# Attention softmax: half of the heads' maxima are subtracted on GpSimd, and ScalarE takes one exponential over four heads

## The chip, the cores and the metric

The kernel runs on one core of one Trainium2 chip. The metric is the device time of one execution in microseconds (us). Three executions of the kernel before took 1132.85, 1136.95 and 1137.94 us (median 1136.95). The execution that was profiled took 1129.16 us.

## The reference, cut to what matters

64 sequences of 128 tokens go through a token embedding, one attention layer with a residual, and one gated feed-forward layer with a residual. The change lies in the softmax of the attention, which has 8 heads:

```
dots = einsum('bhid,bhjd->bhij', q, k) * SCALE
attn = softmax(dots + bias[None], axis=-1)
out  = einsum('bhij,bhjd->bhid', attn, v)
```

For one sequence the logits are 8 heads of 128 queries by 128 keys. In the kernel a query is a partition and a head is 128 columns, so one sequence has a tile of 128 partitions by 1024 columns. The maximum of each head and query is subtracted ahead of the exponential; the division by the sum comes after the product with the values.

## The kernel before, in words

The program has three parts: a preparation, the attention, and the feed-forward layer. The attention takes one sequence per step, called a slot here; four sequences are a group, and slot 0 to slot 3 are the four steps of a group. `grouped` (L490) lays out the slots: the first two groups unrolled, twelve groups in a hardware loop, the last ones unrolled. The engines' order of work is written by hand, one `slot` function for each engine; each engine runs its own list in order and waits on semaphores where it needs another's result. The work is pipelined by sequence: in the slot of sequence n the engines also work on n-1, n-2 and n-3.

TensorE's slot (L584): scores of n (L595); transposes of the normalised output of n-2 (L603), which wait for VectorE (`o_normed`); a unit of the next group's preparation; transposes of the exponentials of n-1 (L614), which wait for ScalarE (`exped`); a second unit; the output projection of n-2 (L623); then the products with the values of n-1 (L637) in two halves, with a third unit of preparation between them. The units in slot 1 begin with the transposes of the split normalised input (L538), those in slot 0 are the values (L565).

ScalarE's slot (L742): eight exponentials of n-1 (L749), one for each head of 128 columns, in place in `lg`, each with that head's negated maximum in `row_max` as a bias per partition; the high half of the output of n-2 (L754); a copy of a TensorE unit; the copy of the transposed exponentials (L760); the copies of the other TensorE units (such as L691); and a deviation for the second layer norm (L767).

VectorE's slot (L909): the residual sum of n-3 (L917), the reciprocals and the normalised output of n-2 (L922, L929, which signal `o_normed`), statistics (L932), the bias added to the scores of n (L937), the low half of the output of n-2 (L941), and the negated maximum over each head of n (L945, which signals `maxed`). In slot 0 VectorE then normalises the next group's embeddings (L899, L904, L906) and splits those of the group after (L873, L875). Of these L899, L906 and L875 read two tensors from SBUF; L937, L941, L917 and L929 read one from PSUM and one from SBUF; L904 and L873 are a cast and a scaling with one input.

GpSimd's slot (L840): in slot 0 three small operations on the next group's variance (L803, L805, L809) and the addition of the output bias to the next group's residual (`add_bias`, L828, 128 by 1024); in slots 1 to 3 a copy of row numbers (L817) and the gathers of the embedding rows (L822); in slot 3 two small operations on a variance (L836, L838). In the kernel before, GpSimd does not wait for `maxed`.

The lines of the two engines that the change touches:

```
for q in range(H):
    last = act.activation(lg[:, b, q, :], lg[:, b, q, :], ACT.Exp, bias=row_max[:, b, q:q + 1])
last.then_inc(exped, 1)
```

```
if s == 0 and is_seq(n + GS):
    rstd_of_h(g + 1)
if s == 0 and is_seq(n + GS):
    add_bias(g + 1)
```

Of the kernel before, what the change touches and what calls it, by code (L numbers as in the profile page):

```python
# [5 lines left out]
ALU = mybir.AluOpType  # L6
ACT = mybir.ActivationFunctionType
# [9 lines left out]
P = 128  # L17
# [8 lines left out]
H = 8  # L26
HP = H // 2
# [342 lines left out]
def is_seq(n):  # L370

    return not isinstance(n, int) or 0 <= n < NSEQ


def wait(eng, sem, value):

    if not isinstance(value, int) or value > 0:
        eng.wait_ge(sem, value)


def attention(nc, t, a, emb, h2):
# [5 lines left out]
    with ExitStack() as ctx:  # L387
        def sb(name, shape, dt):
            return ctx.enter_context(nc.sbuf_tensor(name, shape, dt))

        def sem(name):
            return ctx.enter_context(nc.semaphore(name))
# [15 lines left out]
        lg = sb("lg", [P, 2, H, P], F32)  # L408
        row_max = sb("row_max", [P, 2, H], F32)
# [25 lines left out]
        scores = sem("scores")  # L435
        biased = sem("biased")
        maxed = sem("maxed")
        exped = sem("exped")
        p_turned = sem("p_turned")
        p_copied = sem("p_copied")  # L440
# [43 lines left out]
        def before(g, k):  # L484

            if not isinstance(g, int):
                return g * UNITS + (len(units_of(-2)) + len(units_of(-1)) + k)
            return sum(len(units_of(e)) for e in range(-2, g)) + units_of(g).index(k)
# [195 lines left out]
        @block.scalar  # L684
        def _(act):
            def unit(g, k):
                act.wait_ge(front_done, before(g, k) + 1)

            def copy_raw(G):
                unit(G - 2, RAW)  # L690
                act.copy(eT_hl[:, :], ps_f[:, RAW % 2, 0:GT // 2].bitcast(F16)).then_inc(front_read, 1)  # L691

            def copy_h(G, k):
                if k == H0:

                    wait(act, residual, G)
                    wait(act, stats1, G * 2)
                unit(G - 2, k)
                act.mul(h_res[:, 2 * (k - H0):2 * (k - H0) + 2, :], ps_f[:, k % 2, :].rearrange("p (s f) -> p s f", f=DM),
                        a["h_scale"][:, 0:1]).then_inc(front_read, 1)  # L700

            def copy_normal_split(G):
                unit(G - 1, NORMAL_SPLIT)
                act.copy(xT_hl[:, :], ps_f[:, NORMAL_SPLIT % 2, 0:GT // 2].bitcast(F16)).then_inc(front_read, 1)

            def copy_normal_whole(G, par):
                unit(G - 1, NORMAL_WHOLE)

                wait(act, scores, (G - 1) * GS)
                act.mul(xT[:, par, :], ps_f[:, NORMAL_WHOLE % 2, :], 1.0 / SC_X).then_inc(front_read, 1)  # L710

            def copy_queries(G, par, pair):
                k = Q0 + pair
                unit(G - 1, k)
                act.mul(qT[:, par, pair, :], ps_f[:, k % 2, :], 1.0 / (SC_X * SC_G)).then_inc(front_read, 1)

            def copy_values(G, par, k):
                if k == V0:

                    wait(act, mixed, (G - 1) * GS)  # L720
                unit(G, k)
                act.mul(v_aug[:, par, 2 * k:2 * k + 2, :, 0:DV].rearrange("p s h d -> p (s h) d"),
                        ps_f[:, k % 2, :].rearrange("p (h d) -> p h d", d=DV),
                        1.0 / (SC_X * SC_V)).then_inc(front_read, 1)

            def front_units(g, s, par):

                nxt, raw = is_seq((g + 1) * GS), is_seq((g + 2) * GS)
                if s == 0 and is_seq(g * GS):
                    return [None, lambda: copy_values(g, par, V0), lambda: copy_values(g, par, V1)]  # L730
                if s == 1 and nxt:
                    return [lambda: copy_normal_split(g + 1), lambda: copy_normal_whole(g + 1, 1 - par)] + (
                        [lambda: copy_raw(g + 2)] if raw else [])
                if s == 2 and nxt:
                    return ([lambda: copy_h(g + 2, H0), lambda: copy_h(g + 2, H1)] if raw else [None]) + [
                        lambda: copy_queries(g + 1, 1 - par, 0)]
                if s == 3 and nxt:
                    return [lambda: copy_queries(g + 1, 1 - par, 1), lambda: copy_queries(g + 1, 1 - par, 2),
                            lambda: copy_queries(g + 1, 1 - par, 3)]
                return []  # L740

            def slot(g, s, par):  # L742
                n = g * GS + s
                front = front_units(g, s, par)
                if is_seq(n - 1):
                    b = (s + 1) % 2
                    act.wait_ge(maxed, n)
                    for q in range(H):
                        last = act.activation(lg[:, b, q, :], lg[:, b, q, :], ACT.Exp, bias=row_max[:, b, q:q + 1])  # L749
                    last.then_inc(exped, 1)  # L750
                if is_seq(n - 2):
                    act.wait_ge(o_turned, n - 1)
                    wait(act, projected, n - 3)
                    act.mul(oT_hl[:, s % 2, 0, :], ps_y[:, 0:DM], SC_O).then_inc(o_high, 1)  # L754
                if front and front[0]:
                    front[0]()
                if is_seq(n - 1):
                    act.wait_ge(p_turned, n)
                    wait(act, mixed, n - 2)
                    act.copy(pT[:, b, :, :].rearrange("p (u q) j -> p u (q j)", u=2), ps_p[:, :, :]).then_inc(p_copied, 1)  # L760
                for unit_read in front[1:]:
                    unit_read()
                if is_seq(n - 4):

                    act.wait_ge(aggr2, n - 3)
                    wait(act, dev_maxed, n - 5)
                    act.activation(dev[:, s % 2, :], h2[:, n - 4, :], ACT.Identity, bias=mv2[:, s % GS, 0:1],  # L767
                                   scale=-1.0).then_inc(dev_done, 1)

            def front0():  # L770
                copy_raw(0)
                high_weights(0)
                high_weights(1)
                copy_h(0, H0)
                copy_h(0, H1)
                high_weights(2)
                copy_normal_split(0)
                copy_normal_whole(0, 0)
                for pair in range(HP):
                    copy_queries(0, 0, pair)  # L780
                copy_raw(1)
                for n in range(3, 6):
                    high_weights(n)
                copy_h(1, H0)
                copy_h(1, H1)
                for n in range(6, 9):
                    high_weights(n)

            def high_weights(n):

                act.wait_ge(ffw_turned, n + 1)
                act.activation(transposed(t, n // 3, n % 3, 0), ps_p[:, n % 2, :], ACT.Copy, scale=SC_W).then_inc(ffw_high, 1)

            grouped(act, front0, slot)

        @block.gpsimd
        def _(pool):
            pool.memset(v_aug[:, :, :, :, DV:DV + 1].rearrange("p b s h u -> p (b s h u)"), 1.0).then_inc(ones_set, 1)

            def rstd_of_h(G):  # L800

                pool.wait_ge(stats1, G * 2 + 2)
                pool.tensor_tensor(var1[:, :], mv1[:, :, 1], a["eps"][:, :], ALU.add).then_inc(rstd_step, 1)  # L803
                pool.wait_ge(rstd_step, G * 3 + 1)
                pool.tensor_tensor(rstd1[:, :], var1[:, :], a["minus_half"][:, :], ALU.pow).then_inc(rstd_step, 1)  # L805
                pool.wait_ge(rstd_step, G * 3 + 2)

                wait(pool, x_split, G * 3)
                pool.tensor_tensor(rs1[:, :], rstd1[:, :], a["x_scale"][:, 0:1].to_broadcast([P, GS]), ALU.mult).then_inc(rstd_step, 1)  # L809
# [30 lines left out]
            def slot(g, s, par):  # L840
                n = g * GS + s
                if s == 0 and is_seq(n + GS):
                    rstd_of_h(g + 1)
                if s == 0 and is_seq(n + GS):
                    add_bias(g + 1)
                if is_seq(n + 3 * GS):

                    if s == 1:
                        copy_row_numbers(g + 3, 1 - par)
                        gather(1 - par, 0)  # L850
                        gather(1 - par, 1)
                    if s > 1:
                        gather(1 - par, s)
                if s == 3 and is_seq(n - 4):
                    rstd_of_h2(g - 1)
# [797 lines left out]
```

## Time and profile before

| | |
|---|---|
| Three executions | 1132.85, 1136.95, 1137.94 us |
| Profiled execution | 1129.16 us, span 1127.4 us |
| TensorE (PE) busy | 961.0 us, 85% of the span |
| VectorE (DVE) busy | 838.6 us, 74% |
| ScalarE (ACT) busy | 718.2 us, 64% |
| GpSimd (POOL) busy | 203.7 us, 18% |
| Attention slots | from about 60 to 520 us of the span |

Times in the profile are us from the start of the span. A row of the timeline has the start, the time taken, the engine, the line, the operation, output and inputs, how many instructions were merged, and in square brackets the idle time of the engine ahead of it with what ended it. PEld is TensorE's weight load, which overlaps its matmuls. PEclk is the granted clock of TensorE as a share of full speed (2.4 GHz); its lower level is 0.5 (1.2 GHz).

### The profile page before, as it was taken

How to read it: one execution, taken by the hardware profiler on the slowest of the kernel's cores; microseconds unless marked ns; L12 is line 12 of the kernel's file. 1: busy time of each engine (PE TensorE's matmuls, PEld its weight loads, DVE VectorE, ACT ScalarE, POOL GpSimd, SP SyncE). 2: the span in 40 equal slices, each digit the busy share in tenths (PEclk: the TensorE clock that was granted, in tenths of full speed). 3: DMA queues.
4: the chain of work that ended last, by engine and by line, in shares of the span. 5: the costliest groups of instructions: out<-in, count | busy, mean ns of one | idle time of the engine just before them, and what ended most of it. 6: DMA issues, size and time to landing. Idle time of an engine off the chain costs nothing.

```text
span 1127.4 us, 20072 instructions
## 1 busy us (share of the span) xinstructions
PE 961.0 (85%) x6751; PEld 658.0 (58%) x6751; DVE 838.6 (74%) x1324; ACT 718.2 (64%) x1146; POOL 203.7 (18%) x227
## 2 busy tenths in 40 slices
PE   4578888888888888883898889699996999779998
PEld 4367777777777777772444444244442444368887
DVE  4767777777777777773456655699996999968885
ACT  1367777777777777772333443688886999834342
POOL 4423333333333331100000000233330000000000
PEclk9689999999999999996899999899998999979999
DMA  6000000000000000002644435578874555557672
GB/s 216 6 6 6 6 6 5 5 5 5 5 5 5 5 6 2 1 2 101 281 168 167 164 148 203 192 271 285 284 255 155 195 195 202 201 213 244 223 246 79
DMA packets 43496, 134.29 MB, mean 119 GB/s; under 512 B 5120, under 2 KB 16704, under 8 KB 42816
## 3 DMA queue, kind: packets, MB, share of 16 engines
q1 hardware_dynamic: 40976, 131.45, 32.4%
q0 software_dynamic: 2048, 2.10, 0.8%
q8 instruction: 24, 0.39, 0.1%
q10 hardware_dynamic: 432, 0.22, 0.1%
q14 instruction: 16, 0.13, 0.0%
HBM read 65.59 MB, written 68.16 MB: 119 GB/s over the span
## 4 chain that ended last, share of the span: by engine, by line
PE 25%; DMA 7%; ACT 6%; issue 6%; DVE 4%; POOL 2%; DVEq 1%; SPq 1%; ACTq 0%; POOLq 0%
PE ps_c L1627 12%; PE ps_c L1276 11%; DMA work<-gate_scratch 6%; POOL work L1379 2%; ACT big L1302 2%; DVE work L1391 2%; PE ps_x L1243 2%; ACT work L1335 2%; ACT work L1338 1%; DVE big L1420 1%; ACT wgate_hl L1341 1%; DVEq L1391 1%; DMA xq_hl<-h_scratch 1%; SPq L1188 1%; DVE xq_hl L1485 0%
## 5 line engine op out<-in xcount | busy, mean ns | idle before, releaser
L1627 PE MATMUL ps_c<-xq_hl,wup_hl 128*128 (+1 forms) x1152 | 257.4, 385 | 24.3 <-DVE amax L1415 14.0
L1627 PEld LDWEIGHTS ps_c<-xq_hl,wup_hl 128*128 128x128 f16 x1152 | 112.2, 99 | 169.3 <-issue 29.2
L749 ACT ACTIVATE lg<-lg,row_max 128x128 f32<-128x128 f32 x512 | 155.8, 389 | 0.4 <-DVE row_max L945 0.3
L1276 PE MATMUL ps_c<-wdown_hl,work 128*128 128x256 f16 x1152 | 128.3, 276 | 15.8 <-DVE work L1492 15.8
L637 PEld LDWEIGHTS ps_o<-v_aug,pT 128*128 128x128 f32 x1024 | 126.2, 192 | 23.4 <-ACT pT L760 13.0
L637 PE MATMUL ps_o<-v_aug,pT 128*128 128x33 f32 x1024 | 131.0, 274 | 2.8 <-issue 0.5
L1276 PEld LDWEIGHTS ps_c<-wdown_hl,work 128*128 128x128 f16 x1152 | 113.7, 99 | 30.6 <-issue 16.2
L1627 PE MATMUL ps_c<-xq_hl,wgate_hl 128*128 (+1 forms) x576 | 129.0, 384 | 2.3 <-DVE xq_hl L1400 2.3
L614 PE MATMUL ps_probs<-ident,lg 128*128 128x128 f32 x512 | 74.1, 291 | 50.2 <-ACT lg L749 50.2
L1408 DVE TENSOR_REDUCE amax<-big 128x1536 f32 (+1 forms) x32 | 56.1, 1753 | 66.6 <-ACT big L1302 66.6
L1302 ACT COPY big<-ps_c 128x1536 f32<-128x1536 f32 x32 | 46.0, 1439 | 89.9 <-PE ps_c L1627 89.9
L1348 ACT CAST work<-xq_hl 128x1536 f16<-128x1536 int16 x32 | 47.1, 1472 | 83.7 <-DVE xq_hl L1485 83.7
L614 PEld LDWEIGHTS ps_probs<-ident,lg 128*128 128x128 f32 x512 | 58.7, 147 | 67.9 <-ACT lg L749 67.9
L1627 PEld LDWEIGHTS ps_c<-xq_hl,wgate_hl 128*128 128x128 f16 x576 | 56.7, 99 | 68.6 <-issue 2.7
L760 ACT COPY pT<-ps_probs 128x1024 f32<-128x1024 f32 x64 | 64.8, 1012 | 40.0 <-PE ps_probs L614 40.0
L937 DVE TENSOR_TENSOR lg<-ps_scores,pos_bias 128x1024 f32<-128x1024 f32 x64 | 78.2, 1222 | 5.1 <-PE ps_scores L595 2.6
L945 DVE TENSOR_REDUCE row_max<-lg 128x8 f32<-128x1024 f32 x64 | 77.4, 1209 | 0.1
L595 PE MATMUL ps_scores<-xT,qT 64*128 64x128 f32 x1024 | 75.3, 287 | 1.4 <-DVE wdown_hl L1003 1.4
L595 PEld LDWEIGHTS ps_scores<-xT,qT 64*128 64x128 f32 x1024 | 63.0, 190 | 4.6 <-DVE wdown_hl L1003 1.6
L1314 ACT ACTIVATE work<-big,s_gate 128x1536 f32 (+1 forms) x32 | 50.4, 1575 | 22.9 <-POOL work L1379 20.1
L1379 POOL TENSOR_SCALAR work<-work 128x1536 uint16<-128x1536 f32 x32 | 47.0, 1470 | 99.4 <-DVE big L1420 48.6
L1427 DVE CUSTOM_DVE_ANT_0 wgate_hl<-wgate_hl,work,acc_p 128x1536 int16<-128x1536 int16 x31 | 56.4, 1819 | 8.1 <-POOL work L1379 8.0
(181 smaller groups left out, 1547.4 us busy)
## 6 DMA issues: line engine op xcount, KB each, us to landing
gate_scratch<-big SPq DMA_DIRECT2D x32, 768.0 KB, 3.2
work<-gate_scratch SPq DMA_DIRECT2D x32, 768.0 KB, 4.4
level_scratch<-work SPq DMA_DIRECT2D x32, 384.0 KB, 2.5
work<-level_scratch SPq DMA_DIRECT2D x32, 384.0 KB, 3.3
qu_scratch<-work SPq DMA_DIRECT2D x32, 384.0 KB, 2.5
xq_hl<-qu_scratch SPq DMA_DIRECT2D x16, 768.0 KB, 5.6
h_scratch<-big SPq DMA_DIRECT2D x4, 2048.0 KB, 15.0
xq_hl<-h_scratch SPq DMA_DIRECT2D x16, 512.0 KB, 6.3
```

What stands on the lines that cost most here:

```text
L595: last = pe.matmul(ps_s[:, parity, pair * P:(pair + 1) * P], qT[r, par, pair, s * P:(s + 1) * P], xT[r, par, s * P:(s + 1) * P], start=Tru ...
L614: last = pe.transpose(ps_p[:, q // HP, q % HP * P:(q % HP + 1) * P], lg[:, b, q, :], t["ident32"][:, :])
L637: last = pe.matmul(ps_o[:, h * (DV + 1):(h + 1) * (DV + 1)], pT[:, b, q, :], v_aug[:, par if s else 1 - par, (s - 1) % GS, h, :], start=Tr ...
L749: last = act.activation(lg[:, b, q, :], lg[:, b, q, :], ACT.Exp, bias=row_max[:, b, q:q + 1])
L760: act.copy(pT[:, b, :, :].rearrange("p (u q) j -> p u (q j)", u=2), ps_p[:, :, :]).then_inc(p_copied, 1)
L937: dve.tensor_tensor(lg[:, b, :, :].rearrange("p (u q) j -> p u (q j)", u=2), ps_s[:, :, :], a["bias"][:, :, :, :].rearrange("p u q j -> p ...
L945: dve.tensor_reduce(row_max[:, b, :], lg[:, b, :, :], AX_X, ALU.max, negate=True).then_inc(maxed, 1)
L1276: last = pe.matmul(ps_c[b % 2][:, s // 2, s % 2 * DM:(s % 2 + 1) * DM], o_hl[:, b % 2, xh, k * GT + s * P:k * GT + (s + 1) * P], t["wdown" ...
L1302: act.copy(staged[:, slot, :], banks(ch)).then_inc(g_copied, 1)
L1379: pool.tensor_scalar(lv[:, ch, :], sig, 65536.0, 1.0, ALU.mult, ALU.mult).then_inc(levelled, 1)
L1427: dve.tensor_tensor_reduce(mag[:, ch, :], mag[:, ch, :], lv[:, ch, :], 1.0, 0.0 if first(m) else acc_p[:, 1 - ch:2 - ch], ALU.mult, ALU.ma ...
L1627: last = pe.matmul(ps[:, f, :], w[:, wh, k, cols], xq[:, xh, k, tok], start=i == 0, stop=i == len(terms) - 1)
```

## The change

ScalarE keeps the exponentials with bias for heads 0 to 3 of the tile (512 columns). For heads 4 to 7 GpSimd adds the negated maximum to the logits in place, in one operation of 512 columns with the maxima broadcast over the 128 keys, and ScalarE then takes one exponential of 512 columns without a bias. GpSimd's addition waits for `maxed` in every slot and stands behind the small variance operations and ahead of `add_bias`; ScalarE waits for the new semaphore `shifted` between its fourth exponential and the large one.

```diff
@@ semaphores of attention
         maxed = sem("maxed")
+        shifted = sem("shifted")
         exped = sem("exped")
@@ ScalarE, slot
                     act.wait_ge(maxed, n)
-                    for q in range(H):
-                        last = act.activation(lg[:, b, q, :], lg[:, b, q, :], ACT.Exp, bias=row_max[:, b, q:q + 1])
-                    last.then_inc(exped, 1)
+                    for q in range(HP):
+                        act.activation(lg[:, b, q, :], lg[:, b, q, :], ACT.Exp, bias=row_max[:, b, q:q + 1])
+                    act.wait_ge(shifted, n)
+                    act.activation(lg[:, b, HP:H, :], lg[:, b, HP:H, :], ACT.Exp).then_inc(exped, 1)
@@ GpSimd, slot
                 if s == 0 and is_seq(n + GS):
                     rstd_of_h(g + 1)
+                if is_seq(n):
+                    pool.wait_ge(maxed, n + 1)
+                    pool.tensor_tensor(lg[:, s % 2, HP:H, :], lg[:, s % 2, HP:H, :],
+                                       row_max[:, s % 2, HP:H].unsqueeze(2).to_broadcast([P, HP, P]),
+                                       ALU.add).then_inc(shifted, 1)
                 if s == 0 and is_seq(n + GS):
                     add_bias(g + 1)
```

## Rows read from the trace of the kernel before

**Rows 1.** Busy time of each engine in a stretch of the attention (windows).

```profile
core 0: us, PE busy (x) PEld busy (x) DVE busy (x) ACT busy (x) POOL busy (x), PEclk, DMA share, GB/s
120.00:400.00 280.00, 245.64 (x2251) 207.41 (x2252) 215.66 (x504) 216.60 (x541) 90.45 (x108) 0.99 0.02 5
```

**Rows 2.** The page's costliest groups: busy, mean ns of one, idle before and its releaser.

```profile
L749 ACT ACTIVATE lg<-lg,row_max 128x128 f32<-128x128 f32 x512 | 155.8, 389 | 0.4 <-DVE row_max L945 0.3
...
L614 PE MATMUL ps_probs<-ident,lg 128*128 128x128 f32 x512 | 74.1, 291 | 50.2 <-ACT lg L749 50.2
```

**Rows 3.** Timeline, ScalarE and TensorE, from slot 1 to slot 2 of one group.

```profile
206.78 2.43 ACT L749 ACTIVATE lg<-lg,row_max 128x128 f32<-128x128 f32 x8
...
209.27 1.09 PE L614 MATMUL ps_probs<-ident,lg 128*128 128x128 f32 x8 [0.92 <-ACT lg L749]
...
210.40 1.01 ACT L760 COPY pT<-ps_probs 128x1024 f32<-128x1024 f32 x1 [0.45 <-PE ps_probs L614]
...
211.51 1.05 PE L637 MATMUL ps_o<-v_aug,pT 128*128 128x33 f32 x8
...
212.82 0.59 ACT L691 COPY eT_hl<-ps_front 128x512 f16<-128x512 f16 x1 [0.91 <-PE ps_front L518]
...
213.30 0.51 ACT L767 ACTIVATE dev<-big,mv 128x256 f32 x1
...
213.71 2.43 ACT L749 ACTIVATE lg<-lg,row_max 128x128 f32<-128x128 f32 x8
...
216.20 1.09 PE L614 MATMUL ps_probs<-ident,lg 128*128 128x128 f32 x8 [0.65 <-ACT lg L749]
```

**Rows 4.** Groups by shape: a ScalarE operation from SBUF to SBUF without a per-partition operand.

```profile
L1319 ACT ACTIVATE wgate_hl<-big 128x1536 int16 x28 | 41.1, 1467 | 0.0
```

**Rows 5.** Groups by shape: GpSimd additions, 1024 columns and 4 columns.

```profile
L828 POOL TENSOR_TENSOR big<-h_res,bout_row 128x1024 f32 x10 | 23.6, 2361 | 0.2
...
L803 POOL TENSOR_TENSOR var<-mv,eps 128x4 f32<-128x4 f32 x14 | 2.8, 199 | 104.7 <-DVE mv L891 104.7
```

**Rows 6.** Timeline, VectorE and TensorE, from the maximum of slot 0 into slot 1.

```profile
202.66 1.21 DVE L945 TENSOR_REDUCE row_max<-lg 128x8 f32<-128x1024 f32 x1
...
203.78 0.68 DVE L899 TENSOR_TENSOR x_dup<-emb_rows,rs 128x512 f32<-128x512 f32 x1
...
204.83 0.42 DVE L906 TENSOR_TENSOR x_hl<-x_dup,x_hl 128x256 f16<-128x256 f32 x1
...
206.60 1.16 PE L595 MATMUL ps_scores<-xT,qT 64*128 64x128 f32 x16
...
206.87 0.20 DVE L922 RECIPROCAL inv_sum<-ps_o 128x8 f32<-128x8 f32 x1
...
207.16 0.42 DVE L929 TENSOR_TENSOR o_s<-ps_o,inv_sum 128x256 f32<-128x256 f32 x1
...
207.69 0.44 PE L603 MATMUL ps_y<-ident,o_s 128*128 128x128 f32 x2
```

**Rows 7.** Timeline, VectorE and GpSimd, ahead of the first slot.

```profile
36.09 1.73 DVE L354 TENSOR_TENSOR big<-big,inv_steps 128x1536 int16<-128x1536 f32 x1
36.26 1.62 POOL L803 TENSOR_TENSOR var<-mv,eps 128x4 f32<-128x4 f32 x1 [7.21 <-DVE mv L891]
...
39.25 2.34 POOL L828 TENSOR_TENSOR big<-h_res,bout_row 128x1024 f32<-128x1024 f32 x1
39.33 2.81 DVE L899 TENSOR_TENSOR x_dup<-emb_rows,rs 128x512 f32<-128x512 f32 x1 [1.51 <-POOL rs L809]
```

**Rows 8.** Timeline, TensorE: slot 0 of two groups, from scores to scores.

```profile
199.42 1.16 PE L595 MATMUL ps_scores<-xT,qT 64*128 64x128 f32 x16
...
202.07 1.09 PE L614 MATMUL ps_probs<-ident,lg 128*128 128x128 f32 x8 [1.12 <-ACT lg L749]
...
341.31 1.16 PE L595 MATMUL ps_scores<-xT,qT 64*128 64x128 f32 x16
...
343.97 1.97 PE L614 MATMUL ps_probs<-ident,lg 128*128 128x128 f32 x8 [1.12 <-ACT lg L749]
...
349.74 1.16 PE L595 MATMUL ps_scores<-xT,qT 64*128 64x128 f32 x16
```

**Rows 9.** Windows: granted clock behind the second of these pauses.

```profile
345.00:348.00 3.00, 3.00 (x20) 2.48 (x18) 2.90 (x7) 1.51 (x2) 0.45 (x1) 0.62 0.00 0
```

## The prediction

> **What bounds the kernel now.** I read the windows first, to see the attention by itself. Over 280 us of it TensorE is busy for 246, VectorE for 216, ScalarE for 217 and GpSimd for 90 [rows 1]: nobody is full, so the order of the waits decides. The page's groups say where TensorE stands: 50.2 us ahead of the transposes L614, all released by the exponentials L749 [rows 2]. The timeline shows the ring that this closes [rows 3]. Exponentials start at 206.78; L614 starts at 209.27, 2.49 us later; the copy L760 follows at 210.40, the products L637 at 211.51; between their halves TensorE makes a unit that ScalarE copies (L691), then comes L767, and the next exponentials start at 213.71. Each step waits for the one ahead, so a shorter exponential stage shortens the slot, until TensorE's own order or VectorE is late. TensorE's slack is its idle time ahead of L614: 1.12 us in slot 0 [rows 8], 0.92 in slot 1, 0.65 in slot 2 [rows 3].
>
> **ScalarE's part.** Eight exponentials take 2.43 us at 0.389 each, so they follow each other every (2.43 - 0.389)/7 = 0.292 us [rows 2, 3]. Four take 4 x 0.292 = 1.17 until the next one can start. The large one has no bias, and no row shows 512 columns of it from SBUF. A pass of 1536 columns without a per-partition operand takes 1.467 us [rows 4]. From below: with L760's 1.01 us for 1024 columns [rows 3] the slope is 0.457/512 = 0.89 ns, and 512 columns cost 1.467 - 1024 x 0.00089 = 0.55. From above: on the line from L749's 128 columns with a bias (0.389) to those 1536 the slope is 0.77 ns, and 512 cost 0.389 + 384 x 0.00077 = 0.68. I take the middle, 0.61. The new stage lasts 1.17 + 0.61 = 1.78, a gain of 0.65 us a slot (0.58 to 0.71). It fits into the slack of slots 0, 1 and 2, 0.65 being exactly slot 2's; slot 3 looks like slot 2. Without anything else that is 2.6 us a group.
>
> **GpSimd's addition itself.** 1024 columns cost 2.361 us and 4 cost 0.199 [rows 5]: 2.12 ns a column, so 512 cost 1.28 us. The maxima's broadcast repeats one element, which no row shows; from below half of L828 (1.18), from above all of it (2.36). The addition can start when L945 ends. For the sequence of slot 0 the maximum ends at 203.87 [rows 6] and its exponentials start at 206.78 [rows 3], the large one 1.17 later: 4.1 us of room, for an addition that takes 1.28 and may first stand 0.6 behind L899. So the new wait of ScalarE costs nothing, even at 2.36. GpSimd's load rises by 4 x 1.28 = 5.1 us a group, on 90.45 in 280 us, about 9 in a group of some 28 [rows 1]: still half idle. Queued behind the addition are the gathers and the row numbers; the last gather leaves in slot 3, a slot ahead of its reader, so I cost them at nothing. The variance operations of slot 3 and 0 stand behind one addition and one gather and are due at L899 a slot later: nothing.
>
> **What GpSimd's addition does to VectorE.** This is where I expect the cost. In slot 0, right behind the maximum, VectorE runs L899, L904, L906, L873, L875 [rows 6]. Before, `add_bias` was done by then: it began with the variance operations, ahead of the maximum. Now it stands behind an addition that waits for the maximum, so both run beside these five. The trace shows what such pairs do [rows 7]: L803, normally 0.199 [rows 5], lasted 1.62 beside VectorE's two-input L354 and ended 0.06 after it; L899, normally 0.68 [rows 6], lasted 2.81 when L828 had started 0.08 ahead of it, and ended 0.55 after that. The later one stood still until the earlier was done, having had 0.13 of its own time.
>
> L899 starts 0.09 ahead of the maximum's end and goes first. GpSimd's addition has been issued when L899 ends, while L904 waits for L899's semaphore; so it is next and takes 1.28 - 0.13 = 1.15. L904 runs; then `add_bias`, issued by then, takes 2.36 - 0.13 = 2.23 ahead of L906. The sum, 3.38, less 0.34 in which VectorE would have run anyway (L904 and the first part of L906), is a delay of K = 3.04 us. Bounds: 0 (VectorE keeps its turn), 1.15 (only the addition), 3.6 (no overlap at all).
>
> The Trainium skill (SBUF — State Buffer, Who interferes with whom) states that the two engines share a port pair, that whichever issues first holds it for a whole instruction, and that issue order decides who blocks. By that rule the delay is this K; were VectorE's whole chain counted as issued first, the sum would be the first rival's.
>
> Behind these five, in VectorE's order, stand L917, L922 and L929, and L929 releases TensorE's L603 with 207.69 - 207.58 = 0.11 to spare [rows 6]. L603 and all of slot 1 behind it is late by K, less the slack that slot 1 keeps: 0.92 - 0.65 = 0.27 [rows 3]. A group so changes by -2.60 + 3.04 - 0.27 = +0.17 us. Thirteen full groups: +2. The ends (the first group, the last two) lose some gains and have one delay fewer; I take them as zero, within 3 us.
>
> The Trainium skill (GPSIMD Engine Reference, Elementwise — side-by-side cycle accounting) gives 4497 ns for a two-input addition of 2048 columns. A quarter of it, an estimate by that page, is 1.12 us for the shift instead of 1.28, and the sum would be 2 us lower.
>
> **What TensorE's clock does.** L603's delay leaves TensorE idle for about 3.0 us in slot 1 once per group, from the end of the scores (1.16 after L595) to L603 (1.09 after it now, K later). In the trace the granted clock fell after much shorter pauses: four times in the attention (at 67, 344, 402 and 460 us), after 1.12 to 1.25 us; the window behind one shows 0.62, mostly the lower level of 1.2 GHz [rows 9]. L614 then took 1.97 instead of 1.09, and the slot 349.74 - 341.31 = 8.43 instead of 206.60 - 199.42 = 7.18: 1.25 us [rows 8]. A pause of 1.12 mostly passed without that, as at 202.07; one of 3 us is nowhere in these slots. Ends: no fall (0) or fifteen (one a group), 18.8 us. Nearest are the rows with the longest pauses, and those are the ones that fell, so I take fifteen. Three of the old falls, in slot 0, lose their cause, since that pause shrinks to about 0.5: -3.8. Together +15.
>
> **The sum.** +2 + 15 = +17 us on the profiled execution's 1129.16 (1127.4 of span and 1.8 around it): 1146. The median shown lies 7.8 us above the profiled execution; on that footing the change gives 1136.95 + 17 = 1154.
>
> **The rivals.**
> *VectorE keeps its turn* (faster): the five run through, from L899 to L875, and GpSimd waits. For: L899 does start first, and no row shows an operation of either engine queued behind a pair already in dispute. Against: a semaphore stands between L899 and L904, and GpSimd is waiting by then. Then only the gains remain: some 57 slots with a full wait x 0.65 = -37, and the falls vanish (-4): 1096. It turns where the delay is under about 2.9 us a group. Chance 0.12.
> *Only the addition delays VectorE* (faster): `add_bias` comes late enough. K = 1.15, a group -2.60 + 1.15 - 0.27 = -1.72, thirteen -22; the pause is about as now: 1115. Chance 0.10.
> *The delay comes, the clock stays up* (same): +2 - 4 = 1135, give or take 6 for the ends of the gain and of K. For: the pause lies alone among dense work. Against: rows 8. Chance 0.20.
> *The addition is much slower* (slower): at 2.36 us K rises by 1.1, fifteen times, +16: 1170. Chance 0.06.
> *The gain is not there* (slower): ScalarE's large pass at 0.68 or late for its wait; a gain of 0.55 makes a group 0.4 us worse, +6 in all: 1160, inside the forecast's range. Chance 0.02.
>
> **How the numbers follow.** The forecast, delay and falling clock, has 0.50; its own range is 1143 to 1166 (falls that cost half as much, or K at 3.4). The whole range reaches down through the third rival to the second, 1114, and up to 1166; left out are the first rival and most of the slowest. What a measurement of this kernel can tell from no change is about 0.5%, 5.7 us. Faster: 0.12 + 0.10 + 0.03 of the third; same: 0.13 of it and 0.02 of the forecast; slower: the rest.
>
> **What would show it.** Right: L899 normal and L904 or L906 in slot 0 stretched by 1 to 2 us beside L828; L603 in slot 1 waiting about 3 us for L929; L614 at 1.97 in slot 1; the wait ahead of L614 in slots 0, 2, 3 shorter by 0.65; no wait of ScalarE for GpSimd. Wrong: L906 at 0.42; GpSimd's addition stretched instead; a wait for `shifted`; a granted clock of 1.00 in slot 1.

## The result and the profile after

Four executions of the changed kernel took 1154.93 to 1157.3 us, with a median of 1155.58. The kernel before, run beside it, took 1137.45 us (four executions, 1132.85 to 1139.24). The ratio is 1.0184 (95% interval 1.0155 to 1.0214): the change makes the kernel 18 us slower. The profiled execution took 1157.3 us, with a span of 1155.5.

The windows view of the changed kernel over the same 280 us as [rows 1] comes first. Its columns are the core and the stretch, its length, the busy time and count of each engine, the granted clock of TensorE, the DMA share and GB/s.

```profile
120.00:400.00 280.00, 249.49 (x2089) 214.24 (x2088) 225.91 (x465) 179.29 (x391) 124.93 (x138) 0.89 0.02 5
```

ScalarE is busy for 179 us instead of 217, in part because fewer slots pass in these 280 us: its part of the change works. TensorE gets through fewer matmuls in the same time, and its granted clock, which was 0.99, is 0.89. Both halves of the answer are in this one line: an engine that was relieved, and a clock that fell.

The page's groups give the new instructions; behind the bar are the total, the mean ns of one, and the idle time ahead with what ended it.

```profile
L848 POOL TENSOR_TENSOR lg<-lg,row_max 128x512 f32<-128x512 f32 x64 | 72.2, 1128 | 255.0 <-DVE row_max L952 255.0
...
L615 PE MATMUL ps_probs<-ident,lg 128*128 128x128 f32 x512 | 81.2, 310 | 8.2 <-ACT lg L752 7.2
```

The transposes of the exponentials (L614 before, L615 now) stood idle for 50.2 us waiting for ScalarE [rows 2]; that is 7.2 now. The waits from 60 to 500 us of the span show what took its place (in each row the waiting engine and line, the releaser, total us, how often, the longest):

```profile
PE ps_y L604 <- DVE o_s L936: 37.0, 14, 2.8
...
PE ps_probs L615 <- ACT lg L752: 6.2, 13, 0.5
...
ACT lg L752 <- POOL lg L848: 0.2, 1, 0.2
```

TensorE waits 14 times, up to 2.8 us each, for VectorE's normalised output (L929 before, L936 now). ScalarE waits for GpSimd's addition once, for 0.2 us. The timeline of one group from slot 0 into slot 2 shows where the long wait comes from:

```profile
209.27 1.16 PE L596 MATMUL ps_scores<-xT,qT 64*128 64x128 f32 x16
...
209.43 1.26 ACT L750 ACTIVATE lg<-lg,row_max 128x128 f32<-128x128 f32 x4
...
210.60 0.62 ACT L752 ACTIVATE lg<-lg 128x512 f32<-128x512 f32 x1
...
211.27 1.09 PE L615 MATMUL ps_probs<-ident,lg 128*128 128x128 f32 x8 [0.47 <-ACT lg L752]
...
213.07 0.68 DVE L906 TENSOR_TENSOR x_dup<-emb_rows,rs 128x512 f32<-128x512 f32 x1
213.23 1.42 POOL L848 TENSOR_TENSOR lg<-lg,row_max 128x512 f32<-128x512 f32 x1 [1.33 <-DVE row_max L952]
...
213.79 1.01 DVE L911 CAST x_hl<-x_dup 128x256 f16<-128x256 f32 x1
...
214.61 2.40 POOL L830 TENSOR_TENSOR big<-h_res,bout_row 128x1024 f32 x1
...
214.83 2.46 DVE L913 TENSOR_TENSOR x_hl<-x_dup,x_hl 128x256 f16<-128x256 f32 x1
...
215.79 1.16 PE L596 MATMUL ps_scores<-xT,qT 64*128 64x128 f32 x16
...
219.19 0.42 DVE L936 TENSOR_TENSOR o_s<-ps_o,inv_sum 128x256 f32<-128x256 f32 x1
...
219.67 0.69 PE L604 MATMUL ps_y<-ident,o_s 128*128 128x128 f32 x2 [2.72 <-DVE o_s L936]
...
220.58 1.91 PE L615 MATMUL ps_probs<-ident,lg 128*128 128x128 f32 x8
...
222.61 1.04 POOL L848 TENSOR_TENSOR lg<-lg,row_max 128x512 f32<-128x512 f32 x1 [5.60 <-DVE row_max L952]
...
227.00 1.16 PE L596 MATMUL ps_scores<-xT,qT 64*128 64x128 f32 x16
```

Read it in three steps. *The gain:* from the first exponential (209.43) to the end of the large one (211.22) are 1.79 us, and slot 0 lasts 215.79 - 209.27 = 6.52 us where it lasted 7.18 [rows 8]. *The port:* L906 (L899 before) takes its normal 0.68. The shift L848 was issued 0.16 after it and ends at 214.65, so it needs 0.90 more once L906 is done. The cast L911, normally 0.29, ends 0.15 after the shift. `add_bias` (L830) starts 0.04 before the shift ends, and L913 (L906 before), normally 0.42 [rows 6], ends 0.28 after `add_bias`. VectorE has lost 0.72 + 2.04 = 2.76 us. *The pause:* L604 of slot 1 waits 2.72 us, and when TensorE resumes it is at the lower clock: L604 takes 0.69 instead of 0.44, L615 takes 1.91 instead of 1.09. The slot lasts 227.00 - 215.79 = 11.21 us instead of 6.98.

The windows of TensorE in two slots 1, for TensorE alone (stretch, length, busy time and count, granted clock, DMA share, GB/s), show that the fall isn't equally long everywhere:

```profile
310.80:320.80 10.00, 7.25 (x63) 0.83 0.00 0
215.80:227.00 11.20, 8.48 (x61) 0.70 0.01 3
```

From score to score the groups in the hardware loop have slots of 6.53, 9.8 to 12.4, 6.42 (8.24 once) and 6.50 us, where they had 7.18 (8.4 to 8.5 in two groups), 6.98, 7.07 and 7.15. From the first scores to the last the attention takes 528.38 - 58.98 = 469.4 us; before it was 504.72 - 60.60 = 444.1. Slot 1 takes back more than the other three save: 25.3 us in all, of the 28 us that lie between the two profiled executions (1129.16 and 1157.3).

### The profile page after: what moved, and what is told of

It reads as the page before. It is cut to its first block, busy times and chain, and to the rows that moved or that the text cites. A ratio compares the mean times of both kernels' runs of the same rounds, so it can differ in the third digit from the quotient of the medians.

```text
span 1155.5 us, 19984 instructions
## 1 busy us (share of the span) xinstructions
PE 986.5 (85%) x6751; PEld 685.2 (59%) x6751; DVE 879.5 (76%) x1324; ACT 680.8 (59%) x954; POOL 273.4 (24%) x291
## 4 chain that ended last, share of the span: by engine, by line
PE 24%; DMA 7%; ACT 6%; issue 6%; DVE 4%; POOL 2%; DVEq 1%; SPq 1%; ACTq 0%; POOLq 0%
PE ps_c L1634 12%; PE ps_c L1283 11%; DMA work<-gate_scratch 6%; POOL work L1386 2%; ACT big L1309 2%; DVE work L1398 2%; PE ps_x L1250 2%; ACT work L1342 1%; ACT work L1345 1%; DVE big L1427 1%; ACT wgate_hl L1348 1%; DVEq L1398 1%; DMA xq_hl<-h_scratch 1%; SPq L1195 0%; DVE xq_hl L1492 0%
## 5 line engine op out<-in xcount | busy, mean ns | idle before, releaser
L638 PEld LDWEIGHTS ps_o<-v_aug,pT 128*128 128x128 f32 x1024 | 134.4, 202 | 21.4 <-ACT pT L762 14.0
L638 PE MATMUL ps_o<-v_aug,pT 128*128 128x33 f32 x1024 | 137.7, 281 | 2.2 <-issue 0.5
L848 POOL TENSOR_TENSOR lg<-lg,row_max 128x512 f32<-128x512 f32 x64 | 72.2, 1128 | 255.0 <-DVE row_max L952 255.0
L615 PE MATMUL ps_probs<-ident,lg 128*128 128x128 f32 x512 | 81.2, 310 | 8.2 <-ACT lg L752 7.2
L750 ACT ACTIVATE lg<-lg,row_max 128x128 f32<-128x128 f32 x256 | 81.1, 390 | 0.2
L615 PEld LDWEIGHTS ps_probs<-ident,lg 128*128 128x128 f32 x512 | 66.1, 160 | 22.6 <-ACT lg L752 22.4
L596 PE MATMUL ps_scores<-xT,qT 64*128 64x128 f32 x1024 | 78.0, 294 | 1.4 <-DVE wdown_hl L1010 1.4
L952 DVE TENSOR_REDUCE row_max<-lg 128x8 f32<-128x1024 f32 x64 | 77.3, 1208 | 0.1
L596 PEld LDWEIGHTS ps_scores<-xT,qT 64*128 64x128 f32 x1024 | 65.4, 196 | 4.9 <-DVE wdown_hl L1010 1.6
```

Source lines behind the costliest of these rows:

```text
L596: last = pe.matmul(ps_s[:, parity, pair * P:(pair + 1) * P], qT[r, par, pair, s * P:(s + 1) * P], xT[r, par, s * P:(s + 1) * P], start=Tru ...
L615: last = pe.transpose(ps_p[:, q // HP, q % HP * P:(q % HP + 1) * P], lg[:, b, q, :], t["ident32"][:, :])
L638: last = pe.matmul(ps_o[:, h * (DV + 1):(h + 1) * (DV + 1)], pT[:, b, q, :], v_aug[:, par if s else 1 - par, (s - 1) % GS, h, :], start=Tr ...
L848: pool.tensor_tensor(lg[:, s % 2, HP:H, :], lg[:, s % 2, HP:H, :], row_max[:, s % 2, HP:H].unsqueeze(2).to_broadcast([P, HP, P]), ALU.add) ...
L952: dve.tensor_reduce(row_max[:, b, :], lg[:, b, :, :], AX_X, ALU.max, negate=True).then_inc(maxed, 1)
```

## The experiments

The theory was the prediction's: a gain of 0.65 us in each slot, a delay of VectorE in slot 0 by GpSimd's two additions, and a clock that falls in the pause which that delay makes. The rivals were that the pause alone costs the time (the clock being an accompaniment), that only one of the two additions matters, and that the gain is smaller than thought. Experiments 1 to 4 stand against a kernel before of 1131.28 us (1130.31 to 1134.4), 5 to 7 against one of 1134.66 (1128.61 to 1140.84). All edits are to the changed kernel.

**1. The gain alone.** GpSimd's addition and its semaphore are gone, and the large exponential has scale 0: the kernel leaves out that part of the softmax for heads 4 to 7.

```
-                    act.wait_ge(shifted, n)
-                    act.activation(lg[:, b, HP:H, :], lg[:, b, HP:H, :], ACT.Exp).then_inc(exped, 1)
+                    act.activation(lg[:, b, HP:H, :], lg[:, b, HP:H, :], ACT.Exp, scale=0.0).then_inc(exped, 1)
...
-                if is_seq(n):
-                    pool.wait_ge(maxed, n + 1)
-                    pool.tensor_tensor(lg[:, s % 2, HP:H, :], ...).then_inc(shifted, 1)
```

> Leaves out GpSimd's addition and its semaphore; the large exponential has scale 0, so for heads 4 to 7 every probability is equal (that part of the softmax is left out). Theory (the delay is VectorE's, the gain of 0.65 us a slot is real): slots of 6.5, 6.3, 6.4 and 6.5 us, the casts L911 at 0.29 and L913 at 0.42, no fall of the clock in slot 1; about 1097 us. Rival (the shorter exponential stage is not worth anything, something else paces the slot): 1130 us or more, slots of 7.0 us.

Measured: 1086.23 us (1085.11 to 1088.27), ratio 0.9589 (0.9567 to 0.9612), or -45 us. The slots of a group last 6.53, 6.33, 6.42 and 6.50 us: 25.78 instead of 28.38, exactly the 2.60 that the prediction gave for the gain alone. The time is 11 us under the expected 1097: the kernel before is 6 us faster in this series than beside the changed kernel, and the other 5 stay open. The timeline of slot 0 into slot 1:

```profile
187.77 2.37 POOL L828 TENSOR_TENSOR big<-h_res,bout_row 128x1024 f32 x1
...
190.27 0.68 DVE L899 TENSOR_TENSOR x_dup<-emb_rows,rs 128x512 f32<-128x512 f32 x1
...
190.99 0.29 DVE L904 CAST x_hl<-x_dup 128x256 f16<-128x256 f32 x1
191.31 0.42 DVE L906 TENSOR_TENSOR x_hl<-x_dup,x_hl 128x256 f16<-128x256 f32 x1
...
195.01 1.09 PE L614 MATMUL ps_probs<-ident,lg 128*128 128x128 f32 x8 [0.23 <-ACT lg L750]
```

`add_bias` is done before VectorE's pairs begin, each of these takes its normal time, and L614 runs at the full clock. The gain is real, and the whole of the loss comes with the addition, by itself or by what waits behind it.

**2. The delay alone.** The eight biased exponentials stay; the addition writes to a tile that nobody reads, and ScalarE still waits for it.

```
-                    act.activation(lg[:, b, HP:H, :], lg[:, b, HP:H, :], ACT.Exp).then_inc(exped, 1)
+                    for q in range(HP, H):
+                        last = act.activation(lg[:, b, q, :], lg[:, b, q, :], ACT.Exp, bias=row_max[:, b, q:q + 1])
+                    last.then_inc(exped, 1)
...
-                    pool.tensor_tensor(lg[:, s % 2, HP:H, :], ...
+                    pool.tensor_tensor(spare[:, s % 2, :, :], ...
```

> The eight exponentials with bias as in the kernel before; GpSimd's addition runs in the same place but into a spare tile that nobody reads, and ScalarE waits for it ahead of the fifth exponential. Theory: VectorE's L911 and L913 stretched as in the changed kernel, slots 0, 2 and 3 as before (7.2, 7.1, 7.1), slot 1 of 6.98 + 2.8 - 0.9 = 8.9 us plus 1.0 to 2.3 for the clock; 43 to 62 us over the kernel before, 1180 to 1199 us. Rival (the loss comes from ScalarE's new stage, not from VectorE): 1137 us.

Measured: 1173.66 us (1172.25 to 1176.83), ratio 1.0371 (1.0342 to 1.0401), +42 us, just under the expected band. The timeline has slot 0's transposes (L616) ahead of the pair, and slot 1's wait behind it:

```profile
218.47 1.09 PE L616 MATMUL ps_probs<-ident,lg 128*128 128x128 f32 x8 [1.12 <-ACT lg L754]
...
220.90 1.01 DVE L914 CAST x_hl<-x_dup 128x256 f16<-128x256 f32 x1
...
221.95 2.46 DVE L916 TENSOR_TENSOR x_hl<-x_dup,x_hl 128x256 f16<-128x256 f32 x1
...
226.79 0.69 PE L605 MATMUL ps_y<-ident,o_s 128*128 128x128 f32 x2 [2.63 <-DVE o_s L939]
```

L914 and L916 (L911 and L913 in the changed kernel) take the same 1.01 and 2.46, L605 waits 2.63 us, and slot 1 lasts 9.8 to 10.0 us in most groups and 11.0 in three of the twelve. The delay is what the theory says; I had expected longer falls of the clock.

The two parts don't add up: -45 and +42 would leave -3, and the change costs +18. Three things lie in between. Where slot 1 waits for VectorE, its own 0.65 us of gain is lost: 14 x 0.65 = 9 us. The clock falls for longer in the changed kernel: slot 1 there lasts 10.95 us or more in eight of the twelve groups of the loop, here in three, some 10 us in all. And the three falls in slot 0 of the kernel before, 4 us, are gone in both parts, so their sum counts them twice. By the lengths of the slots these three make 23 us, and the sum of the parts is 23 us short.

**3. `add_bias` ahead of the wait for the maximum.** Only the order of GpSimd's two additions in slot 0 is changed.

```
+                if s == 0 and is_seq(n + GS):
+                    add_bias(g + 1)
                 if is_seq(n):
                     pool.wait_ge(maxed, n + 1)
...
-                if s == 0 and is_seq(n + GS):
-                    add_bias(g + 1)
```

> One edit to the changed kernel: the addition of the output bias stands ahead of the wait for the maximum again, so only the 512-column addition runs beside VectorE's five. Theory: L911 still about 1.0 us, L913 back at 0.42; L604 in slot 1 late by 0.7, which costs 0.35 us; no fall of the clock there; groups of 26.1 us, 1101 to 1106 us. Rival A (any GpSimd work behind the maximum costs the same): 1145 us or more. Rival B (the page's lock holds GpSimd, not VectorE): as the next kernel.

Measured: 1106.55 us (1104.72 to 1107.67), ratio 0.9775 (0.9752 to 0.9798). A good kernel, and a miss: slot 1 lasts 7.5 to 7.7 us, not 6.7. The timeline says why:

```profile
193.44 2.35 POOL L830 TENSOR_TENSOR big<-h_res,bout_row 128x1024 f32 x1
193.47 1.21 DVE L952 TENSOR_REDUCE row_max<-lg 128x8 f32<-128x1024 f32 x1
194.60 1.74 DVE L906 TENSOR_TENSOR x_dup<-emb_rows,rs 128x512 f32<-128x512 f32 x1
195.75 1.49 POOL L850 TENSOR_TENSOR lg<-lg,row_max 128x512 f32<-128x512 f32 x1
196.37 1.01 DVE L911 CAST x_hl<-x_dup 128x256 f16<-128x256 f32 x1
...
200.23 0.44 PE L604 MATMUL ps_y<-ident,o_s 128*128 128x128 f32 x2 [1.74 <-DVE o_s L936]
```

`add_bias` starts only at 193.44, 2.65 us after the scores of its slot (190.79); before it started 1.23 after them (200.65 and 199.42 [rows 8]). In the trace GpSimd's chain ahead of it is the shift of slot 3 (188.27), the last gather, and the five small operations on the variances, each starting as the one before ends: waiting for slot 3's maximum has pushed the whole queue. So `add_bias` now holds up L906 (1.74 instead of 0.68), and the shift, behind it, still holds up L911. The delay is 1.06 + 0.72 = 1.78 us. With this pause of 1.74, slot 1 is a microsecond longer, as after a fall of the clock, in only two of the loop's twelve groups (8.96 and 8.68 us).

**4. The shift kept away from VectorE's five.** As 3, and in slot 0 the shift waits until VectorE has finished them.

```
                     pool.wait_ge(maxed, n + 1)
+                    if s == 0 and is_seq(n + 2 * GS):
+                        pool.wait_ge(e_split, (g + 2) * 2 + 2)
+                    elif s == 0 and is_seq(n + GS):
+                        pool.wait_ge(x_split, (g + 1) * 3 + 3)
```

> As the kernel with the bias first, and in slot 0 GpSimd's addition also waits until VectorE has finished its five. Theory: no operation of VectorE is stretched, and the addition of slot 0 still ends about 0.7 us ahead of the large exponential; slots of 6.5, 6.3, 6.4 and 6.5 us, 1096 to 1100 us, 4 to 6 us under the kernel with the bias first alone. Rival (the later addition makes ScalarE wait): a wait of L752 for L848 in slot 1 and a time at or over that kernel's.

Measured: 1112.12 us (1110.25 to 1113.49), ratio 0.9818 (0.9792 to 0.9843), 5.6 us slower than 3. The expectation missed:

```profile
68.72 0.63 ACT L752 ACTIVATE lg<-lg 128x512 f32<-128x512 f32 x1 [1.96 <-POOL lg L854]
...
202.35 2.36 POOL L830 TENSOR_TENSOR big<-h_res,bout_row 128x1024 f32 x1
203.51 1.75 DVE L910 TENSOR_TENSOR x_dup<-emb_rows,rs 128x512 f32<-128x512 f32 x1
205.30 0.29 DVE L915 CAST x_hl<-x_dup 128x256 f16<-128x256 f32 x1
...
206.79 1.04 POOL L854 TENSOR_TENSOR lg<-lg,row_max 128x512 f32<-128x512 f32 x1 [2.08 <-DVE e_hl L886]
...
207.18 0.68 DVE L978 COPY dev_max<-dm 128x4 f32 x1
...
207.87 0.63 ACT L752 ACTIVATE lg<-lg 128x512 f32<-128x512 f32 x1 [0.17 <-POOL lg L854]
```

The cast is normal again, as meant. But the first operation still stands behind `add_bias`; the shift now meets a small copy of VectorE (0.68, normally 0.17); and ScalarE does wait, 11 times and 3.7 us in all: 0.17 us here, 1.96 in the first group, where slot 1 lasts 11.82 us. Slot 1 is otherwise down to 7.4 us, yet in five of fourteen groups it lasts 8.7, with a fall of the clock. By the slots, the first group is what makes this kernel the slower one: its slots 0 to 2 take 24.24 us, 18.43 in experiment 3, and all that follows takes 1 us more than there, as the more frequent falls use up what the shorter slots give. Pushing the addition later spends the slack that made its wait free.

**5. The pause filled.** The changed kernel, with 20 transposes that nobody reads while TensorE waits in slot 1. The delay stays; only the idleness goes.

```
+                if s == 1 and is_seq(n - 2) and is_seq(n - 1 + GS):
+                    wait(pe, p_copied, n - 1)
+                    for q in range(20):
+                        pe.transpose(ps_p[:, ...], t["ident32"][:, :], t["ident32"][:, :])
```

> The changed kernel with 20 transposes of a constant tile added on TensorE in slot 1, ahead of the wait for VectorE; nobody reads them, and they take about 2.3 of the 2.7 us for which TensorE stands there. VectorE's delay stays. Theory (the pause costs twice: by itself, and by the granted clock that falls behind it): granted clock near 1.00 in slot 1, L615 at 1.09 instead of 1.91, slot 1 of 8.7 to 8.9 us instead of 9.8 to 11.3; 20 to 30 us under the changed kernel of the same call. Rival (the lower clock is hidden by VectorE's lateness): slot 1 and the time as in the changed kernel, or longer by the added work.

Measured: 1125.51 us (1124.85 to 1129.82), ratio 0.9924 (0.9893 to 0.9955), 29.6 us less than the changed kernel beside it. The windows (same columns as above) and the timeline:

```profile
120.00:400.00 280.00, 269.54 (x2468) 229.39 (x2468) 244.35 (x509) 194.80 (x428) 134.84 (x150) 1.00 0.03 5
```

```profile
208.79 2.46 DVE L917 TENSOR_TENSOR x_hl<-x_dup,x_hl 128x256 f16<-128x256 f32 x1
...
210.84 2.40 PE L602 MATMUL ps_probs<-ident 128*128 128x128 f32 x20
...
213.63 0.44 PE L608 MATMUL ps_y<-ident,o_s 128*128 128x128 f32 x2 [0.38 <-DVE o_s L940]
...
214.12 1.04 PE L619 MATMUL ps_probs<-ident,lg 128*128 128x128 f32 x8
```

VectorE is as late as before (2.46 again), but the granted clock is 1.00, the transposes behind the wait take 1.04 instead of 1.91, and slot 1 lasts 8.63 to 8.67 us in ten of the loop's twelve groups, 8.52 in two. This tells the two costs apart: the delay itself makes slot 1 longer by 8.65 - 6.98 = 1.67 us than in the kernel before, and by 8.65 - 6.33 = 2.32 than with the gain alone (experiment 1); all that the changed kernel has above 8.65 is the clock.

**6. `add_bias` a slot later.** One character: GpSimd adds the bias in slot 1, behind that slot's shift.

```
-                if s == 0 and is_seq(n + GS):
+                if s == 1 and is_seq(n + GS):
                     add_bias(g + 1)
```

> The changed kernel with the addition of the output bias moved from slot 0 to slot 1, behind that slot's addition of the maximum, where VectorE runs nothing that reads two tensors from SBUF. Only the 512-column addition then runs beside VectorE's five in slot 0. Theory: L906 at 0.68 and L913 at 0.42, L911 alone at 1.0; slot 1 of 6.6 to 6.8 us without a fall of the clock, other slots 6.4 to 6.5; 4 to 6 us over the kernel that leaves the addition out, about 0.965 of the kernel before. Rival (GpSimd becomes late for ScalarE in slot 2, since the bias, the row numbers and two gathers stand ahead): a wait of L752 for L848 and slots 2 of 7 us or more.

Measured: 1091.74 us (1090.44 to 1095.57), ratio 0.9632 (0.9602 to 0.9663): the fastest kernel of the study with the whole computation in it. Windows and timeline:

```profile
120.00:400.00 280.00, 266.15 (x2455) 224.31 (x2455) 250.70 (x548) 211.02 (x464) 147.43 (x163) 1.00 0.03 6
```

```profile
193.59 1.42 POOL L848 TENSOR_TENSOR lg<-lg,row_max 128x512 f32<-128x512 f32 x1 [1.33 <-DVE row_max L952]
194.14 1.01 DVE L911 CAST x_hl<-x_dup 128x256 f16<-128x256 f32 x1
195.19 0.43 DVE L913 TENSOR_TENSOR x_hl<-x_dup,x_hl 128x256 f16<-128x256 f32 x1
...
198.00 0.44 PE L604 MATMUL ps_y<-ident,o_s 128*128 128x128 f32 x2 [0.68 <-DVE o_s L936]
...
201.93 2.36 POOL L830 TENSOR_TENSOR big<-h_res,bout_row 128x1024 f32 x1
```

The shift still holds up L911 by 0.72 us, but L913 is normal; the wait in slot 1 is 0.68 us, the clock stays at 1.00, and slot 1 lasts 6.5 to 6.64 us. The rival fell: ScalarE waits for the addition once, for 0.2 us, and slot 2 lasts 6.42. The group of 26.06 us is 0.28 above experiment 1's. So the order of two additions on an engine that is about half busy (125 of 280 us in the changed kernel, 147 here) decides whether this change costs 2% or brings 3.7%.

**7. The changed kernel again**, unedited, beside 5 and 6.

> The changed kernel as it is, for comparison on the same chip: slot 1 of 9.8 to 11.3 us, 1.8% over the kernel before.

Measured: 1155.13 us (1152.2 to 1157.39), ratio 1.0187 (1.015 to 1.0224), with the same slots as the first time.

## Why the prediction was right, and which terms were off

The forecast was 1154 us, the result 1155.58. The mechanism holds in its order of events; two terms of the sum were mis-sized, one coming out 7 us lower than forecast and one 11 us higher, and they cancel in part. That the kernel comes out slower, and why, was foreseen; that the forecast lies within 2 us of the median is luck.

- **The gain** was right. The stage is 1.79 us (1.78 forecast), the large exponential 0.62 (0.61), slots 0, 2 and 3 shorter by 0.65 each, and experiment 1 shows 2.60 a group when nothing takes it back.
- **The wait of ScalarE** for the addition costs nothing (0.2 us in the whole execution), as forecast.
- **The order at the port** was right, instruction for instruction: L906, shift, L911, `add_bias`, L913. The rule cited from the Trainium skill (SBUF — State Buffer, Who interferes with whom) holds here: what was issued first ran to its end, and what was blocked ended 0.15 to 0.28 us after it. That a port is what the two share is that page's account; the traces show the order and the lengths. The rival that VectorE keeps its turn falls: GpSimd got in between L906 and L911 and between L911 and L913, which a semaphore separates. No run leaves the semaphore out, so that it is the reason is not shown.
- **The size of the delay** was a little off: K is 2.76 us, 3.04 forecast. The shift takes 1.04 us when alone, not 1.28. The price from the Trainium skill (GPSIMD Engine Reference, Elementwise — side-by-side cycle accounting), an estimate of 1.12 for 512 columns, lay nearer than my line through 4 and 1024 columns. By experiment 5 a group changes by -3 x 0.65 + 1.67 = -0.28 us without the clock, where I had +0.17. Of this 0.45, K explains 0.28. The rest is slot 1's slack: from L603 to the next scores TensorE takes 199.32 - 194.12 = 5.20 us in experiment 1, and from the same transposes (L608) 218.38 - 213.63 = 4.75 in experiment 5, so the slack was 0.45 and not 0.27.
- **"Nothing" for what is queued behind the addition** failed as a step. The gathers and variance operations do become late; experiment 3 shows it. In the changed kernel `add_bias` stood behind the shift anyway, so it didn't show in the sum.
- **The clock** fell as forecast, in slot 1 behind the wait, in every one of the fourteen groups from the second on (fifteen forecast); L615 (L614 before) took 1.4 to 1.9 us there. Two steps behind that number failed. The rows with a fall were not those with the longest pauses: in slot 0 of the kernel before, pauses of 1.11 to 1.14 us were followed by a fall in three groups and by none in eleven, two of 1.14 among these. Those rows did not give a fall in every group: fifteen was a guess that came out close. And the size: I took 1.25 us a fall from [rows 8]. Against the same slots of experiment 5, six falls cost 1.1 to 1.4 us, seven 2.3 to 2.6, and one 5.6 over two slots: 30.7 us in all, 2.2 on average. The length of the pause does not explain this: it was 2.75 us ahead of a fall of 1.3 (the slot at 310.81) and of one of 2.5 (185.16).
- **The three old falls** in slot 0 are gone, as forecast, but the reason given, the shorter pause there, is not shown: in experiment 2 that pause is still 1.12 us, and they are gone as well.

The sum so reads: delay and gain together about -9 us (experiment 5 against its kernel before: 1125.51 - 1134.66; -2 forecast, the three lost falls included), the clock +29.6 (forecast +18.8). It comes to +20.5 on that chip, +18 on the first; +17 was forecast. The third rival, a delay without a falling clock, is what experiment 5 runs: 9 us under its kernel before, where the rival gave 2. Why one fall costs 1.2 us and another 2.5 after the same pause stays open, and so does why a pause of 1.12 us was followed by a fall in some groups of the kernel before.

## What to carry to other kernels

Work that is moved to an idle engine brings a wait with it, and everything behind that wait on the engine moves too: here the costly instruction was not the new addition but an old one queued behind it, which met VectorE's instructions for the first time. So list what stands in the queue behind a new wait, and let the long and patient work go elsewhere. And when a pause appears on TensorE, price the clock beside it: here it cost about as much as the pause itself, 2.2 us a group beside the 2.3 of experiment 5.

## What was not expected of the hardware

- VectorE's smallest copies are held up as well: a copy of 128 by 4 took 0.68 us beside the shift in experiment 4, 0.17 alone.
- The maximum (L952) is not: in experiment 3 it took its usual 1.21 us wholly inside `add_bias`, beside which L906 stood still.
- Reading one repeated element per head doesn't show as a cost: the addition takes 1.04 us for 512 columns, under half of the 2.36 that `add_bias` takes for 1024.
- Filling a pause of TensorE with 20 matmuls that nobody reads made the kernel 29.6 us faster; the work cost nothing that the trace shows, since its engine was waiting anyway.
